# The token weights' matrix in two transfers, x of k=0 between them, and the first step of token weights in two parts

## The chip, the cores and the metric

The kernel runs on the eight cores of one Trainium2 chip, one batch row on each core and the same weights on all; the cores exchange nothing. The metric is the device time of one launch in microseconds, set by the slowest core. Within a core the engines run queues of their own: TensorE (PE; PEld is its weight load), VectorE (DVE), ScalarE (ACT), GpSimd (POOL) and SyncE (SP), which issues nearly all transfers. They meet at semaphores only.

## The reference

One block of a vision tower. A token step with a factored weight builds the hidden rows, a class token is put in front, and then come layer norm with causal attention of 16 heads and layer norm with a routed low-rank feed-forward part, each with a residual. What the change touches is the first line:

```python
# x: (8, 512, 256, 4), weighted_sum: (256, 256), weight: (256, 4)
h = einsum('bhid,oi,od->bho', x, weighted_sum, weight)            # token step
h = concatenate([broadcast_to(cls_tok, ...), h], axis=1)
h = h + attention(layernorm(h), WQ, WK, WV, WO)                   # causal, 16 heads
h = h + ffn(layernorm(h), router_w, router_b, w1, w2, lin2_w, lin2_b)
```

For each of the four d, the weight of the token product is weighted_sum transposed, each column o scaled by weight[o, d]. Per core x is then 1024 rows (i and d) by 512 tokens, contracted over its rows.

## The kernel before, in words

**The order.** A text of letters (WEAVE) sets the order of all steps. Each letter takes the next step of a stream (STREAMS); every engine walks the whole list and does its own share of each step, in that order. A step that waits holds up all steps behind it on that engine.

**The token stage.** The contraction is cut into eight tiles k of 128 rows, two for each d (HT = 2). Matmuls run in a format that holds part of the mantissa, so each operand is split in a high part (_hi, a copy by ScalarE) and a rest (_lo, a subtraction by VectorE), and a product takes three matmuls.

- Row d (letter g, L433): TensorE spreads row d of the small weight over 128 partitions into PSUM. Four warm-up matmuls (L427) come first.
- wtok d (letter w): VectorE multiplies that row with the matrix ws (ws_sb, 256 KB) into wtok, 128x512 (L1092), for both tiles of d at once; ScalarE copies it to wtok_hi (L895).
- rest_w d (letter o): VectorE makes wtok_lo (L1098).
- x k (letter x): ScalarE copies x_raw to x_hi (L899). rest k (letter r): VectorE makes x_lo (L1102).
- tok (letters k for tokens 0 to 255, K for 256 to 511): six matmuls of 128x256 for a tile and half of the tokens (L408). The first tok waits for x_lo of k=0 and for wtok_lo of d=0.

**The transfers.** SP issues ws first (L720), then x of k=0 and of k=1 (L722, 256 KB each), then x for d = 1 to 3 (L724, 512 KB each), then the class token and the weights of the later stages. All go through one queue. ScalarE issues the small row of weights (w_row, 4 KB).

**Later.** shift (L1186 to L1189 on VectorE) takes the row maxima of the scores together with those of the class token, four times; cst (L1157) is the reduction into cs that it reads.

Of the kernel before, what the change touches and what calls it, by code (L numbers as in the profile page):

```python
# [12 lines left out]
ALU = mybir.AluOpType  # L13
ACT = mybir.ActivationFunctionType
AX_X = mybir.AxisListType.X
F32 = mybir.dt.float32
# [4 lines left out]
P = 128  # L21
B, S, IN, DD = 8, 512, 256, 4
# [4 lines left out]
HT = D // P  # L27
# [57 lines left out]
def ffn(p):  # L85
# [19 lines left out]
    "g": [("warm", 4), ("row", 0), ("row", 1), ("row", 2), ("row", 3)],  # L105
    "D": [("fill",)] * 40,
    "P": [("pad",)] * 40,
    "w": [("wtok", d) for d in range(DD)],
    "o": [("rest_w", d) for d in range(DD)],
    "x": [("x", k) for k in range(KX)],  # L110
    "r": [("rest", k) for k in range(KX)],
    "k": [("tok", 0, k) for k in range(KX)],
# [12 lines left out]
    "f": [("seed", 0)] + FFN_A[:-1] + FFN_B[:1] + FFN_A[-1:] + [("store", 0), ("seed", 1)] + FFN_B[1:] + [("store", 1)],  # L125
}
WEAVE = """
gggwxwogxx rgxowKrxkr worrrxxkxk krrhouKkkk lukzKKKzhl uKKzzKljzj jzhljuujjc
qhcqjjlmhm hcmqqmvsmm mAvmAlmAam amsmchlmcm acAAmhamaa aAmAsamamA ahcaamaBaa
aaBamaBamc ammhaBBmbb BbbmbabsaB BbaBBabbaB BabblBBblb baaBBbbabb bbbbblabbf  # L130
bbbMbMfbMb MMfbfMbffM bfMffbffbf bfbfffffff ffffffffff ffffff
"""


# [20 lines left out]
PVS = [s for s in SCHEDULE if s[0] == "pv"]  # L155
DIAG = [s for s in EXPS if s[3] >= 2 * s[1]]

class Ring:  # L160
# [49 lines left out]
def build(nc, xT, cls_tok, wrow, wsT, wqk, wv, wo, rw, rb, w1, w2, lw, lb, out):  # L210
    ctx = ExitStack()
    with ctx:
# [3 lines left out]
        def sem(name):  # L216
            return ctx.enter_context(nc.semaphore(name))
# [76 lines left out]
        def ring(name, banks):  # L294
# [3 lines left out]
        mids = ring("mids", (double[0][:, 0, :], double[0][:, 1, :]))  # L298
        tok_sums = (bank[2], bank[3])
        ffn_sums = ((double[1][:, 0, :], double[1][:, 1, :]), (bank[2], bank[3]))  # L300
        tok_w, cls_in, wqk_in_s, wv_in_s, w1_in_s, small_in, w2_in, lw_in = (
            sem(n) for n in ("tok_w", "cls_in", "wqk_loaded", "wv_loaded", "w1_loaded", "small_in", "w2_in", "lw_in"))

        wrow_in, row_full, ones_set, warm_set = sem("wrow_in"), sem("row_full"), sem("ones_set"), sem("warm_set")
        x_in = [sem(f"x_in{i}") for i in range(KX // 2 + 1)]
        consts, dve_step = sem("consts"), sem("dve_step")
        identb_ready, va_set, vcls_set = (sem(n) for n in ("identb_ready", "va_set", "vcls_set"))
# [64 lines left out]
        def x_rows(d):  # L372

            return xT[IN * d:IN * (d + 1), :].rearrange("(p a) t -> p a t", a=HT)

        def row_bank(d):
            return (bank[0][:, 0:D], bank[1][:, 0:D], double[0][:, 1, 0:D], double[1][:, 0, 0:D])[d]

        def half_tiles(p):
            return (2 * p, 2 * p + 1)  # L380
# [21 lines left out]
        def _(pe):  # L402
# [30 lines left out]
                T.matmul(row_bank(d), ones_row[0:1, :], w_row[0:1, d, :], start=True, stop=True, skip_group_check=True).then_inc(row_full, 1)  # L433

            def tok(pair, k):
                pe.wait_ge(wtok_split, k // HT + 1)
                pe.wait_ge(x_split, k + 1)
                for t in (2 * pair, 2 * pair + 1):
                    ins = three(tok_sums[pair][:, D * (t % 2):D * (t % 2 + 1)], ((x_hi, wtok_hi), (x_hi, wtok_lo), (x_lo, wtok_hi)),
                                lambda a: a[:, k, t * P:(t + 1) * P], lambda b: b[:, k, :], k == 0 and t % 2 == 0, k == KX - 1)  # L440
                if k == KX - 1:
                    ins.then_inc(tok_full, 1)
# [274 lines left out]

        @block.sync
        def _(sp):
            sp.dma_start(ws_sb[:, :, :], wsT.rearrange("(p a) o -> p a o", a=HT)).then_inc(tok_w, 16)  # L720
            for k in range(HT):
                sp.dma_start(x_raw[:, k, :], x_rows(0)[:, k, :]).then_inc(x_in[k], 16)  # L722
            for d in range(1, DD):
                sp.dma_start(x_raw[:, HT * d:HT * (d + 1), :], x_rows(d)).then_inc(x_in[d + 1], 16)  # L724
            sp.dma_start(hn[:, CLS, :], cls_tok).then_inc(cls_in, 16)
            sp.dma_start(wqk_in[:, :, :], wqk.rearrange("(k p) n -> p k n", p=P)).then_inc(wqk_in_s, 16)
            sp.dma_start(wv_in[:, :, :], wv.rearrange("(k p) n -> p k n", p=P)).then_inc(wv_in_s, 16)
            sp.dma_start(w1_in[:, :, :], w1.rearrange("(k p) n -> p k n", p=P)).then_inc(w1_in_s, 16)
            sp.dma_start(wo_sb[:, :, :], wo.rearrange("(k p) n -> p k n", p=P)).then_inc(small_in, 16)
            sp.dma_start(rw_sb[:, :, :], rw.rearrange("(k p) n -> p k n", p=P)).then_inc(small_in, 16)  # L730
            sp.wait_ge(rb_cleared, 1)
            sp.dma_start(rb_sb[0:NE, :], rb[0:1, :].rearrange("a e -> e a")).then_inc(small_in, 16)
            sp.dma_start(lb_sb[:, :], lb).then_inc(small_in, 16)

            def h(pair):
                if pair:

                    sp.wait_ge(tok_full, 2)
                    sp.dma_start(w2_raw[:, :, :], w2.rearrange("(c p) f -> p c f", p=P)).then_inc(w2_in, 16)
                    sp.dma_start(lw_raw[:, :, :], lw.rearrange("(c p) n -> p c n", p=P)).then_inc(lw_in, 16)  # L740

            def shifted(p, hh):

                general.taken(sp, ("shift", p, hh))
                for e in range(2):
                    sp.dma_start(qs[ROWS * e + ROW_M:ROWS * e + ROW_M + 2, PAIRS * hh:PAIRS * (hh + 1), HALF * p:HALF * (p + 1)].bitcast(F32),
                                 mT[HH * e:HH * (e + 1), p, hh, :]).then_inc(shift_in[p][hh], 16)

            def store(p):
                for o in range(HT):  # L750
                    sp.wait_ge(out_ready, HT * p + o + 1)
                    c0 = WIDE * p
                    sp.dma_start(out[o * P:(o + 1) * P, c0:c0 + columns(p)], outT[:, o, 0:columns(p)]).then_inc(stored, 16)

            does = {"h": h, "shifted": shifted, "store": store}
            for kind, *args in SCHEDULE:
                if kind in does:
                    does[kind](*args)
            sp.wait_ge(stored, 2 * HT * 16)
# [103 lines left out]
        def _(act):  # L863
# [26 lines left out]
                        ins = A.activation(blocks[:, which, :, :, k, :], heads, ACT.Copy)  # L890
                    ins.then_inc(pick_set, 1)

            def wtok_step(d):
                act.wait_ge(wtok_ready, d + 1)
                A.activation(wtok_hi[:, HT * d:HT * (d + 1), :], wtok[:, d % 2, :, :], ACT.Copy).then_inc(wtok_hi_ready, 1)  # L895

            def x(k):
                act.wait_ge(x_in[x_load(k)], 16)
# [141 lines left out]
        def _(dve):  # L1040
# [42 lines left out]
            def zc1():  # L1083
                normalise(variances("cls1"), CLS, 1)

            def wtok_step(d):
                if d == 0:
                    dve.wait_ge(tok_w, 16)
                dve.wait_ge(row_full, d + 1)
                if d >= 2:  # L1090
                    dve.wait_ge(wtok_split, d - 1)
                V.tensor_tensor(wtok[:, d % 2, :, :], row_bank(d).rearrange("p (a o) -> p a o", a=1).broadcast_to([P, HT, D]), ws_sb[:, :, :],  # L1092
                                ALU.mult).then_inc(wtok_ready, 1)

            def rest_w(d):
                tiles = slice(HT * d, HT * (d + 1))
                dve.wait_ge(wtok_hi_ready, d + 1)
                V.tensor_tensor(wtok_lo[:, tiles, :], wtok[:, d % 2, :, :], wtok_hi[:, tiles, :].bitcast(F32), ALU.subtract).then_inc(wtok_split, 1)  # L1098

            def rest(k):  # L1100
                dve.wait_ge(x_hi_ready, k + 1)
# [75 lines left out]

            def shift(p, hh):

                for qt in half_tiles(p):  # L1180
                    for u in max_units(qt, hh)[-2:]:
                        scores.taken(dve, u)
# [137 lines left out]
```

## Time and profile before

| | us |
|---|---|
| median of 3 runs (149.14, 150.56, 150.68) | 150.56 |
| the profiled execution | 150.77 |
| its span, core 3, the slowest | 149.0 |
| spans of the eight cores | 145.5 to 149.0 |
| TensorE busy on core 3 | 136.1 (91%) |
| VectorE busy on core 3 | 91.7 (61%) |
| ScalarE busy on core 3 | 76.9 (52%) |

The profile shows one execution on its slowest core. Its times count from the first instruction of the span, and the launch adds what lies between the span and the execution's time. Matmuls overlap, so TensorE's busy time is not a measure of its work; how far apart two matmuls start is. In square brackets behind an instruction stand the idle time of its engine ahead of it and, behind an arrow, what ended it. A row of several instructions (x2) gives the start of the first and the time to the end of the last.

### The profile page before, as it was taken

To read this page: it belongs to the slowest core of one execution; us is meant where nothing else is said; L and a number is where in the kernel's file an instruction comes from. 1 tells how busy PE (TensorE), PEld (TensorE's weight loads), DVE (VectorE), ACT (ScalarE), POOL (GpSimd) and SP (SyncE) were. 2 spreads that over 40 slices of the span, in tenths; PEclk is the share of its full clock that TensorE was granted. 3 is DMA by queue.
4 is the path that set the end of the run, shared out by engine and by line. 5 is a ranking of instruction groups with operands and counts; after the bars stand their busy time and mean duration, and the time that the engine had idled before them with its cause. 6 is when DMAs were issued, how large, how long until landed. Compare 5 with 4: busy or idle time off the path is not lost.

```text
span 149.0 us, 2806 instructions; the slowest of 8 cores (145.5 to 149.0 us)
## 1 busy us (share of the span) xinstructions
PE 136.1 (91%) x1061; PEld 105.8 (71%) x1061; DVE 91.7 (61%) x210; ACT 76.9 (52%) x143; POOL 42.5 (29%) x61
## 2 busy tenths in 40 slices
PE   6879998878979799999998989999999999999992
PEld 2579997756637474545565547668898989999991
DVE  4597967755684927989899536556386547311220
ACT  2676434647735145576874686571804435453342
POOL 6500321003090129745111331994010250000000
PEclk9999999996899969999999999999999999999999
DMA  4899400997000000000000000000000000020002
GB/s 84 223 302 333 153 4 2 319 281 244 4 0 0 7 0 4 7 0 4 0 4 0 4 4 0 0 4 2 0 0 4 0 0 0 4 71 0 0 2 70
DMA packets 4767, 7.99 MB, mean 54 GB/s; under 512 B 721, under 2 KB 2961, under 8 KB 4754
## 3 DMA queue, kind: packets, MB, share of 16 engines
q1 hardware_dynamic: 4752, 7.81, 17.1%
q8 instruction: 8, 0.13, 0.4%
q14 instruction: 5, 0.04, 0.1%
q10 hardware_dynamic: 2, 0.00, 0.0%
HBM read 7.22 MB, written 0.53 MB: 52 GB/s over the span
## 4 chain that ended last, share of the span: by engine, by line
PE 71%; DVE 15%; DMA 5%; ACT 2%; issue 2%; SPq 1%; POOL 0%; ACTq 0%; DVEq 0%
PE bank L408 35%; PE double L408 10%; DVE top L1176 10%; PE bank L599 5%; PE bank L415 5%; PE double L580 5%; DMA x_raw<-in_x 4%; PE double L561 3%; PE double L481 3%; PE bank L532 2%; PE double L557 2%; DVE ks L1140 2%; DMA qs<-mT 1%; ACT pt L961 1%; DVE raw L1268 1%
## 5 line engine op out<-in xcount | busy, mean ns | idle before, releaser
L1176 DVE TENSOR_REDUCE top<-double 128x2 f32<-128x768 f32 (+3 forms) x22 | 24.1, 1123 | 6.3 <-PE double L561 6.2
L961 ACT ACTIVATE pt<-double 128x1024 f32<-128x1024 f32 (+1 forms) x24 | 20.5, 881 | 13.6 <-PE double L580 13.3
L1275 DVE TENSOR_TENSOR g_lo<-g,g_hi 128x258 fp32r<-128x258 f32 (+1 forms) x16 | 6.8, 424 | 16.4 <-ACT g_hi L1022 14.0
L844 POOL TENSOR_SCALAR_AFFINE_SELECT pt<-pt 128x512 f32<-128x512 f32 x16 | 10.2, 647 | 18.8 <-ACT pt L961 18.8
L408 PE MATMUL bank<-tT_hi,w_hi 128*128 128x258 f32 (+1 forms) x48 | 14.1, 294 | 0.2
L776 POOL TENSOR_TENSOR rstd<-veps,minus_half 128x2 f32<-128x2 f32 (+1 forms) x6 | 4.8, 804 | 31.2 <-DVE veps L1061 31.2
L408 PE MATMUL bank<-tT_lo,w_hi 128*128 128x258 f32 (+1 forms) x48 | 13.5, 282 | 0.0
L408 PE MATMUL bank<-tT_hi,w_lo 128*128 128x258 f32 (+1 forms) x48 | 13.5, 281 | 0.0
L408 PE MATMUL bank<-wtok_hi,x_hi 128*128 128x256 f32 x32 | 10.6, 331 | 1.3 <-DVE x_lo L1102 1.3
L599 PE MATMUL bank<-pt,va 128*32 128x256 f32 (+1 forms) x192 | 11.6, 351 | 0.0
L580 PE MATMUL double<-qs,ks 64*128 64x256 f32 (+1 forms) x96 | 10.2, 312 | 1.3 <-DVE top L1176 0.8
L580 PEld LDWEIGHTS double<-qs,ks 64*128 64x128 f32 x96 | 7.0, 190 | 5.6 <-issue 2.8
L561 PE MATMUL double<-ks,qs 64*128 64x128 f32 (+3 forms) x64 | 10.9, 388 | 0.0
L408 PE MATMUL bank<-wtok_lo,x_hi 128*128 128x256 f32 x32 | 10.2, 320 | 0.0
L408 PE MATMUL bank<-wtok_hi,x_lo 128*128 128x256 f32 x32 | 10.2, 318 | 0.0
L796 POOL TENSOR_TENSOR w_lo<-w_raw,w_hi 128x512 fp32r<-128x512 f32 x8 | 10.1, 1281 | 0.3 <-ACT w_hi L878 0.3
L408 PEld LDWEIGHTS bank<-tT_hi,w_hi 128*128 128x128 f32 x48 | 9.0, 188 | 0.7 <-DVE raw L1268 0.6
L408 PEld LDWEIGHTS bank<-tT_lo,w_hi 128*128 128x128 f32 x48 | 9.1, 189 | 0.0
L408 PEld LDWEIGHTS bank<-tT_hi,w_lo 128*128 128x128 f32 x48 | 9.1, 189 | 0.0
L408 PEld LDWEIGHTS bank<-wtok_hi,x_hi 128*128 128x128 f32 x32 | 7.4, 231 | 2.0 <-issue 2.0
L557 PE MATMUL double<-maskq,identb 128*128 128x128 bf16 (+2 forms) x44 | 7.3, 247 | 1.6 <-DVE top L1176 0.7
L481 PE MATMUL double<-parts,pick 64*128 64x512 f32 x32 | 5.7, 461 | 2.4 <-DVE ks L1140 1.1
(193 smaller groups left out, 351.3 us busy)
## 6 DMA issues: line engine op xcount, KB each, us to landing
w_raw<-in_w SPq DMA_DIRECT2D x1, 2048.0 KB, 10.9
x_raw<-in_x SPq DMA_DIRECT2D x3, 512.0 KB, 9.7
lw_raw<-in_lw SPq DMA_DIRECT2D x1, 1024.0 KB, 13.4
x_raw<-in_x SPq DMA_DIRECT2D x2, 256.0 KB, 5.6
wqk_in<-in_wqk SPq DMA_DIRECT2D x1, 512.0 KB, 10.9
w_in<-in_w SPq DMA_DIRECT2D x1, 512.0 KB, 11.6
out_h<-outT SPq DMA_DIRECT2D x2, 129.0 KB, 2.0
ws_sb<-in_ws SPq DMA_DIRECT2D x1, 256.0 KB, 3.3
```

Source lines behind the costliest of these rows:

```text
L408: ins = T.matmul(ps, lhs(a), rhs(b), start=first and i == 0, stop=last and i == len(products) - 1, skip_group_check=True)
L415: ins = T.transpose(dst(ps), src, ident[0:n, 0:n])
L481: ins = T.matmul(ps[:, u, :], pick[rows_of(u), which, b, :], parts[rows_of(u), part, tile, :], start=(part == 0), stop=(part == 1))
L557: T.matmul(ps[:, e, 0:w * n].rearrange("p (h n) -> p h n", h=w)[:, :, n - P:n], identb[:, :], maskq[:, :].rearrange("p (a n) -> p a n", a= ...
L561: ins = T.matmul(ps[:, e, i * n:(i + 1) * n], qs[rows_of(e), s0 + i, qt * P:(qt + 1) * P], ks[rows_of(e), s0 + i, 0:n], start=False, stop= ...
L580: ins = T.matmul(ps[:, e, i * n:(i + 1) * n], ks[rows_of(e), 2 * g + i, kt * P:(kt + 1) * P], qs[rows_of(e), 2 * g + i, q0:q0 + n], start= ...
L599: ins = T.matmul(ps[32 * j:32 * j + 32, q0:HALF], va[:, kt, 4 * g + j, :], pt[:, slot, e, i * n:(i + 1) * n], start=(kt == 0), stop=last, ...
L796: G.tensor_tensor(cut(rest), cut(loaded), cut(high).bitcast(F32), ALU.subtract).then_inc(w_part if part == 0 else w_split, 1)
L844: G.affine_select(out=tiles, in_=tiles, compare_op=ALU.is_ge, fill=0.0, base=0, pattern=[[0, 2], [0, 2], [1, P]], channel_multiplier=-1).t ...
L961: A.activation(pt[:, u % PT_SLOTS, :, 0:n], ps[:, :, 0:n], ACT.Exp, scale=DK ** -0.5).then_inc(free, 1)
L1176: V.tensor_reduce(dst, ps[:, :, 0:w * n].rearrange("p e (s n) -> p e s n", s=w), AX_X, ALU.max).then_inc(free, 1)
L1275: V.tensor_tensor(g_lo[:, slot, 0:n], g[:, slot, 0:n], g_hi[:, slot, 0:n].bitcast(F32), ALU.subtract).then_inc(g_lo_ready, 1)
```

## The change

ws goes in two transfers, one for each tile (a = 0, 1), each with a semaphore of its own, and x of k=0 is issued between them. wtok of d=0 and wtok_lo of d=0 become two steps each, on VectorE and on ScalarE, for one tile (128x256); the other d keep whole steps. tok of k=0 then waits for the first part of wtok_lo, tok of k=1 for the second. The order text gets one w and one o more. Besides, shift waits for the semaphore of its cst.

```diff
-    "w": [("wtok", d) for d in range(DD)],
-    "o": [("rest_w", d) for d in range(DD)],
+    "w": [("wtok", 0, 0), ("wtok", 0, 1)] + [("wtok", d, None) for d in range(1, DD)],
+    "o": [("rest_w", 0, 0), ("rest_w", 0, 1)] + [("rest_w", d, None) for d in range(1, DD)],
...
-gggwxwogxx rgxowKrxkr worrrxxkxk krrhouKkkk lukzKKKzhl uKKzzKljzj jzhljuujjc
+gggwwxwoog xxrgxowKrx krworrrxxk xkkrrhouKk kklukzKKKz hluKKzzKlj zjjzhljuuj
...
+def token_part(d, a):
+    if a is None:
+        return slice(HT * d, HT * (d + 1)), slice(0, HT), d + 1
+    return slice(a, a + 1), slice(a, a + 1), a
...
             def tok(pair, k):
-                pe.wait_ge(wtok_split, k // HT + 1)
+                pe.wait_ge(wtok_split, k + 1 if k < HT else k // HT + 2)
...
         def _(sp):
-            sp.dma_start(ws_sb[:, :, :], wsT.rearrange("(p a) o -> p a o", a=HT)).then_inc(tok_w, 16)
             for k in range(HT):
+                sp.dma_start(ws_sb[:, k, :], wsT.rearrange("(p a) o -> p a o", a=HT)[:, k, :]).then_inc(tok_w[k], 16)
                 sp.dma_start(x_raw[:, k, :], x_rows(0)[:, k, :]).then_inc(x_in[k], 16)
...
-            def wtok_step(d):
-                act.wait_ge(wtok_ready, d + 1)
-                A.activation(wtok_hi[:, HT * d:HT * (d + 1), :], wtok[:, d % 2, :, :], ACT.Copy).then_inc(wtok_hi_ready, 1)
+            def wtok_step(d, a):
+                tiles, own, n = token_part(d, a)
+                act.wait_ge(wtok_ready, n + 1)
+                A.activation(wtok_hi[:, tiles, :], wtok[:, d % 2, own, :], ACT.Copy).then_inc(wtok_hi_ready, 1)
...
-            def wtok_step(d):
+            def wtok_step(d, a):
+                tiles, own, n = token_part(d, a)
                 if d == 0:
-                    dve.wait_ge(tok_w, 16)
+                    dve.wait_ge(tok_w[a], 16)
                 dve.wait_ge(row_full, d + 1)
                 if d >= 2:
-                    dve.wait_ge(wtok_split, d - 1)
-                V.tensor_tensor(wtok[:, d % 2, :, :], row_bank(d).rearrange("p (a o) -> p a o", a=1).broadcast_to([P, HT, D]), ws_sb[:, :, :],
+                    dve.wait_ge(wtok_split, d)
+                V.tensor_tensor(wtok[:, d % 2, own, :], row_bank(d).rearrange("p (a o) -> p a o", a=1).broadcast_to([P, own.stop - own.start, D]), ws_sb[:, own, :],
                                 ALU.mult).then_inc(wtok_ready, 1)
-            def rest_w(d):
-                tiles = slice(HT * d, HT * (d + 1))
-                dve.wait_ge(wtok_hi_ready, d + 1)
-                V.tensor_tensor(wtok_lo[:, tiles, :], wtok[:, d % 2, :, :], wtok_hi[:, tiles, :].bitcast(F32), ALU.subtract).then_inc(wtok_split, 1)
+            def rest_w(d, a):
+                tiles, own, n = token_part(d, a)
+                dve.wait_ge(wtok_hi_ready, n + 1)
+                V.tensor_tensor(wtok_lo[:, tiles, :], wtok[:, d % 2, own, :], wtok_hi[:, tiles, :].bitcast(F32), ALU.subtract).then_inc(wtok_split, 1)
...
             def shift(p, hh):
+                general.taken(dve, ("cst", p))
```

On SP's queue, at the head of the program, the transfers stood like this before (ws_sb is the matrix of token weights, x_raw the input; 128x512 is 256 KB).

```order
L720 DMA ws_sb<-in_ws 128x512
L722 DMA x_raw<-in_x 128x512 x2
L724 DMA x_raw<-in_x 128x1024 x3
L725 DMA hn<-in_cls_tok 128x256
L726 DMA wqk_in<-in_wqk 128x2x512
```

And with the change:

```order
L729 DMA ws_sb<-in_ws 128x256
L730 DMA x_raw<-in_x 128x512
L729 DMA ws_sb<-in_ws 128x256
L730 DMA x_raw<-in_x 128x512
L732 DMA x_raw<-in_x 128x1024 x3
```

The first transfer is cut in two, its second half comes behind x of k=0, and all behind that are one place further back.

On VectorE, where the token stage begins, before (bank and double are the PSUM tiles with the spread rows; in brackets the semaphores that an instruction waits for, tok_w that of ws):

```order
L1092 TENSOR_TENSOR wtok<-bank,ws_sb 128x512 [waits row_full,tok_w,dve_step]
L1092 TENSOR_TENSOR wtok<-bank,ws_sb 128x512 [waits row_full]
L1098 TENSOR_TENSOR wtok_lo<-wtok,wtok_hi 128x512 [waits wtok_hi_ready]
L1102 TENSOR_TENSOR x_lo<-x_raw,x_hi 128x512 [waits x_hi_ready]
L1098 TENSOR_TENSOR wtok_lo<-wtok,wtok_hi 128x512 [waits wtok_hi_ready]
```

And with the change:

```order
L1102 TENSOR_TENSOR wtok<-bank,ws_sb 128x256 [waits row_full,tok_w0,dve_step]
L1102 TENSOR_TENSOR wtok<-bank,ws_sb 128x256 [waits row_full,tok_w1]
L1102 TENSOR_TENSOR wtok<-bank,ws_sb 128x512 [waits row_full]
L1108 TENSOR_TENSOR wtok_lo<-wtok,wtok_hi 128x256 [waits wtok_hi_ready] x2
L1112 TENSOR_TENSOR x_lo<-x_raw,x_hi 128x512 [waits x_hi_ready]
```

Two instructions became two halves each, and the second of them waits for the second transfer of ws; wtok of d=1, wtok_lo of d=0 and x_lo of k=0 stand behind it.

On ScalarE, at the same place, before (x_in0 is the semaphore of x of k=0):

```order
L895 ACTIVATE wtok_hi<-wtok 128x512 [waits wtok_ready]
L899 ACTIVATE x_hi<-x_raw 128x512 [waits x_in0]
L895 ACTIVATE wtok_hi<-wtok 128x512 [waits wtok_ready]
L899 ACTIVATE x_hi<-x_raw 128x512 [waits x_in1]
L899 ACTIVATE x_hi<-x_raw 128x512 [waits x_in2] x2
```

And with the change:

```order
L904 ACTIVATE wtok_hi<-wtok 128x256 [waits wtok_ready] x2
L908 ACTIVATE x_hi<-x_raw 128x512 [waits x_in0]
L904 ACTIVATE wtok_hi<-wtok 128x512 [waits wtok_ready]
L908 ACTIVATE x_hi<-x_raw 128x512 [waits x_in1]
L908 ACTIVATE x_hi<-x_raw 128x512 [waits x_in2] x2
```

Both parts of wtok_hi of d=0 stand ahead of x_hi of k=0; the rest of the row is as it was. TensorE's row is the same in both.

## Rows read from the trace of the kernel before

**Rows 1.** Page, head line: the span of the slowest core.

```profile
span 149.0 us, 2806 instructions; the slowest of 8 cores (145.5 to 149.0 us)
```

**Rows 2.** Chain of work that ended last, in order of time: start us, us, what.

```profile
1.25 5.51 DMA x_raw<-in_x
...
6.78 0.64 ACT x_hi L899
...
7.45 0.70 DVE x_lo L1102
...
8.28 12.22 PE bank L408 x78
```

**Rows 3.** Timeline of core 3, VectorE: start us, us, instruction, idle before.

```profile
4.57 1.44 DVE L1092 TENSOR_TENSOR wtok<-bank,ws_sb 128x512 f32<-128x512 f32 x2 [1.54 <-PE bank L433]
...
8.05 0.69 DVE L1098 TENSOR_TENSOR wtok_lo<-wtok,wtok_hi 128x512 fp32r<-128x512 f32 x1
8.66 0.69 DVE L1092 TENSOR_TENSOR wtok<-double,ws_sb 128x512 f32<-128x512 f32 x1
```

**Rows 4.** Timeline of core 3, ScalarE, the same stretch.

```profile
5.29 0.63 ACT L895 ACTIVATE wtok_hi<-wtok 128x512 fp32r<-128x512 f32 x1 [0.28 <-DVE wtok L1092]
6.78 0.63 ACT L899 ACTIVATE x_hi<-x_raw 128x512 fp32r<-128x512 f32 x1 [0.86 <-DMA x_raw<-in_x]
```

**Rows 5.** Transfers by line: count, KB each, median us from issue to landing.

```profile
x_raw<-in_x SPq DMA_DIRECT2D x2, 256.0 KB, 5.6
...
ws_sb<-in_ws SPq DMA_DIRECT2D x1, 256.0 KB, 3.3
```

**Rows 6.** Timeline of core 3, SP's queue: when the transfers are issued.

```profile
0.81 0.37 SPq L720 DMA_DIRECT2D ws_sb<-in_ws  x1
1.25 0.88 SPq L722 DMA_DIRECT2D x_raw<-in_x  x2
```

**Rows 7.** Core 3 by stretches: busy of each engine, granted clock, DMA share, GB/s.

```profile
3.20:5.20 2.00, 1.99 (x5) 1.61 (x6) 0.63 (x1) 1.80 (x7) 1.56 (x9) 1.00 0.70 98
...
7.20:9.20 2.00, 0.92 (x4) 0.95 (x5) 1.75 (x3) 1.54 (x4) 0.00 (x0) 1.00 1.16 338
```

**Rows 8.** Chain of work, later: the two z tiles of 128x256 on VectorE.

```profile
26.19 0.04 DVE z L1067
...
26.52 0.42 DVE z L1067
```

**Rows 9.** Timeline of core 3, ScalarE: a copy of 128x256.

```profile
29.11 0.38 ACT L932 ACTIVATE at<-bank 128x256 f32<-128x256 f32 x1 [0.33 <-PE bank L408]
```

**Rows 10.** Chain of work, just ahead of a shift on VectorE.

```profile
66.42 0.05 DVEq L195
66.47 0.04 issue
```

**Rows 11.** Timeline of core 3, TensorE: matmuls of the token product.

```profile
8.63 0.42 PE L408 MATMUL bank<-wtok_lo,x_hi 128*128 128x256 f32 x1
...
8.85 0.41 PE L408 MATMUL bank<-wtok_hi,x_lo 128*128 128x256 f32 x1
...
14.17 0.28 PE L408 MATMUL bank<-wtok_hi,x_hi 128*128 128x256 f32 x1
...
14.29 0.28 PE L408 MATMUL bank<-wtok_lo,x_hi 128*128 128x256 f32 x1
```

**Rows 12.** Timeline of core 5, TensorE: first matmul, rise of the clock, a wait.

```profile
7.52 0.55 PE L408 MATMUL bank<-wtok_hi,x_hi 128*128 128x256 f32 x1 [0.86 <-DVE x_lo L1102]
...
10.43 0.29 PE L408 MATMUL bank<-wtok_lo,x_hi 128*128 128x256 f32 x1
...
16.35 0.38 PE L408 MATMUL bank<-wtok_hi,x_hi 128*128 128x256 f32 x1 [0.77 <-DVE wtok_lo L1098]
```

**Rows 13.** Spans and mean granted clock by core.

```profile
core 3: 149.0 us, clock 0.977
core 4: 145.5 us, clock 1.000
```

## What I predict, and how I come to it

> **What bounds the kernel now.** I read the span first, then the chain of work that ended last, then the first 24 us engine by engine. The page and the chain are those of core 3, the slowest of the profiled execution: 149.0 us of a reported 150.77 us, so 1.77 us lie outside the span [rows 1]. The median of the runs shown is 150.56 us, 0.21 us below that execution.
>
> The chain begins with a transfer. x of k=0, issued second on SP's queue, lands after 5.51 us, at 6.76. ScalarE then makes x_hi (start 6.78), VectorE makes x_lo (start 7.45), and TensorE starts the token product at 8.28. From there it runs without a break for 12.22 us and 78 matmuls [rows 2]. So each tenth by which that first matmul moves can reach the end: nothing on the slowest core catches it up before 20.5 us.
>
> What has slack matters as much. The weight side is early: VectorE starts the first two wtok at 4.57 and is done with them by 6.01 [rows 3]. ScalarE finishes wtok_hi of step 0 at 5.92 and stands idle 0.86 us until x lands [rows 4]. The matrix ws, 256 KB, landed at 4.1 (issued 0.81, 3.3 us to landing) [rows 5, 6].
>
> **The change part by part.**
>
> *The transfers.* Before, ws (256 KB) stands in front of x k=0 (256 KB). Now 128 KB of ws, x k=0, the other 128 KB of ws, x k=1. So x k=0 is the last of 384 KB instead of 512, and the second half of ws is the last of 512 KB, the place in the byte order that x k=0 had. When does that place land? The rate is 98 GB/s in 3.2 to 5.2 us and 338 in 7.2 to 9.2 [rows 7]: there is a slow stretch between ws (4.1) and x k=0 (6.76), and x k=1 follows some 0.7 us behind (issue 1.69; the two have a median of 5.6 us, the first 5.5, so the second 5.7, which is 7.4) [rows 2, 5]. If the slow stretch is one of time, 512 KB still end at 6.76. If it belongs to the first reads of x, then x k=0 ends 128 KB earlier (0.38 us at 338 GB/s) and the half of ws behind it fills that gap: 6.76 again. I take 6.76 for the second half of ws. Bounds: without any slow stretch it lands one 256 KB transfer (0.78 us at 338 GB/s) after 4.1, at 4.9; with a second such pause, 1.9 us (2.66 minus 0.78), at 8.6, which would put the time 1.9 us above the forecast.
>
> One more transfer is issued, 0.44 us of SP's queue by half of the row of two (0.88). All issues behind it come that much later. x k=1 lies queued from 1.69 to 7.4, so this is hidden; without that cover it would cost 0.44 us [rows 5, 6].
>
> *Who waits for the second half.* This is the point of the sum. On VectorE the second part of wtok step 0 now waits for it, and queued behind that instruction are wtok of step 1, both parts of wtok_lo of step 0, and then x_lo of k=0, in this order. On ScalarE the second part of wtok_hi stands ahead of x_hi of k=0. So x of k=0 can land early and nothing is done with it. The first matmul needs x_lo, and x_lo needs all of VectorE's row to go by.
>
> The durations: 128x512 on VectorE starts every 0.60 us (8.05, 8.66) [rows 3]; 128x256 every 0.33 us and takes 0.42 (the two z tiles, 26.19 and 26.52) [rows 8]. Counting from 6.78, as x_hi does now (0.02 after the landing): second part of wtok 0.33, wtok of step 1 0.60, two parts of wtok_lo 0.33 each, which is 1.59, so x_lo starts at 8.37 instead of 7.45. ScalarE's branch is shorter: 0.42 for the part of wtok, 0.38 for the part of wtok_hi, by another 128x256 copy [rows 9], and 0.63 for x_hi [rows 4], gives 8.21. From the start of x_lo to the first matmul 0.83 us as before (7.45 to 8.28). First matmul: 9.20, **0.92 us later**. In short: 1.59 us of VectorE's work that had been done under the wait for x is now done after it, in place of the 0.67 us between the starts of x_hi and x_lo.
>
> Behind that point nothing differs: the order on VectorE from x_lo of k=0 on, and on TensorE from the first matmul on, is the same, so the later waits move along. That the product of k=0 now needs only the first part of wtok_lo is worth nothing, as x_lo comes after both. Two halves cost VectorE 0.06 us more than a whole (2 x 0.33 against 0.60), twice; it is in the sum.
>
> *The wait added to shift.* VectorE now also waits for its own reduction into cs, which stands several instructions ahead of shift in its queue. The price is one waiting instruction more: before shift the chain shows one such, 0.05 us and a gap of 0.04 [rows 10]. Four shifts, one on the chain: +0.09; 0 to 0.36.
>
> *What the later start is worth.* Core 3 runs its first matmuls of the product 0.21 us apart and, from 14.17 on, 0.12 apart: the lower level of the clock (1.2 GHz) and then the higher (2.4 GHz) [rows 11], though the granted clock of these stretches stands as 1.00 [rows 7]. If the rise moves along with the start, the delay costs 0.92 us. If the rise keeps its time, work that would have run at half speed runs at full, and it costs half, 0.46. If a core's rise comes later by more than its start, it costs more: core 3 rose 5.9 us after its first matmul of the product, core 5 2.9 us (7.52 to 10.43) [rows 12]. A core that goes from the short to the long interval pays 0.46 plus half of 3.0. I take the middle, 0.92, as the time is that of the slowest of eight cores whose rises are spread.
>
> Sum: 149.0 + 0.92 + 0.09 = 150.0 us of span, 151.8 with what lies outside it, less 0.21 to the median: **151.6 us**, 0.7% slower.
>
> **A rule to weigh.** Core 3's x k=0 took 5.51 us from issue [rows 2]. The Trainium skill (DMA: Bandwidth & Descriptors, "Anatomy of one DMA") fits a transfer as about 2.0 us plus bytes by 436 GB/s, measured on another issuing path. By that, an estimate, 512 KB from the first issue at 0.81 would be there at 4.0, for ws and for x k=0 in either order. The trace has 6.76 for those bytes, so it disagrees by 2.7 us here, and the sum goes by the trace.
>
> **The rivals.**
>
> *The second half of ws lands early, and the kernel gets faster.* The pause hits only x's early rows and does not hold what is behind. The two orders break even when that half lands at 5.84 (6.76 minus 0.92). At the bound, 4.9, VectorE is held by nothing but itself, the first matmul starts 2.42 us later (1.59 + 0.83), at 7.3, and the time is 150.56 - 0.96 + 0.09 = 149.7. For it: 338 GB/s is reached once the slow stretch is over. Against: that half lies behind x k=0 on one queue, and what lies behind x k=0 now came 0.7 us after it, not before. By the fit of the Trainium skill (DMA: Bandwidth & Descriptors, "Anatomy of one DMA") that half would be there at 4.0, before VectorE needs it, so the page speaks for this rival; the trace of x k=0 speaks against.
>
> *The rise of the clock keeps its time on the slowest core:* half the price, 150.56 + 0.46 + 0.09 = 151.1. For it: core 3's rise lies 5.9 us behind its start, far enough that a later start need not move it.
>
> *The rise comes late:* 150.56 + 0.46 + 1.5 + 0.09 = 152.6. For it: TensorE's idle stretch ahead of the product grows by 0.92 us, and the two intervals of 2.9 and 5.9 us exist side by side in one execution. Against: a core with an early rise waits for data later (core 5 waits 0.77 us at 16.35 [rows 12]), which takes back part.
>
> *It doesn't show.* The cores' spans run from 145.5 to 149.0, and the slow ones have the lower mean clock, 0.977 against 1.000 [rows 13]: which core is slowest is set by clock, not by the first 10 us. The time would be 150.6.
>
> **How the numbers follow.** Forecast (151.3 to 151.9): 0.45. Half price: 0.17. Late rise: 0.18, with a second pause of the queue in it. Early half: 0.10. Nothing: 0.10. The predicted time is the first, 151.6. About 1% is what a measurement of this kernel can tell from no change; 1% slower is 152.07, which the late rise passes and little of the forecast: 0.22. 1% faster is 149.05, which even the early half reaches only with luck: 0.05. Within 1%: 0.73. The range runs from 150.0, which leaves out most of the early half, to 152.9, which takes in the late rise.
>
> **What would show each step.** In the changed profile: the second part of wtok should start near 6.8, with a wait for ws ahead of it, and x_hi of k=0 should no longer start at the landing of x but behind wtok_hi. The first matmul of the product should stand near 9.2. x k=0 should be there by about 6.4 and lie unused. Had the second part of wtok started before 5.8, the first matmul would come before 8.28 and the forecast's sign would be wrong. If the first matmul is at 9.2 and the time has not grown, the steps to the start hold and the carrying to the end fails.

## The result, and the profile after

The changed kernel takes a median of 153.1 us (4 runs, 151.39 to 154.73) beside 150.62 for the kernel before; the ratio of the two kernels is 1.0138, 95% interval 1.0082 to 1.0194. A second series, twelve runs beside others of before, gave 1.0087 [1.0054, 1.012], median 152.13. So it is slower by about 1%, where 0.7% was forecast; the range to 152.9 holds the second median and misses the first by 0.2. Ratios and the mean spans below are those of undisturbed executions alone (152.53 us on average in the first series), and as the profiled one, of 154.73 us, is not among them, only its first 24 us are read, in which the granted clock is 1.00.

The page's head line, as [rows 1], and the chain of work that ended last, as [rows 2] (start us, us, what):

```profile
span 153.0 us, 2813 instructions; the slowest of 8 cores (147.0 to 153.0 us)
```

```profile
1.70 6.45 DMA ws_sb<-in_ws
8.17 1.02 DVE wtok L1102 x2
...
10.61 11.96 PE bank L416 x78
```

The chain no longer begins with x of k=0 but with the second half of ws, which lands at 8.15 on core 5. The 78 matmuls behind the start of the product take 11.96 us, against 12.22: nothing behind that start has changed much, only the start is later. The stretch in full, timelines of the same core, VectorE, ScalarE and TensorE, as [rows 3, 4, 11]:

```profile
4.23 0.42 DVE L1102 TENSOR_TENSOR wtok<-bank,ws_sb 128x256 f32<-128x256 f32 x1 [1.21 <-PE bank L441]
8.17 1.02 DVE L1102 TENSOR_TENSOR wtok<-bank,ws_sb 128x256 f32<-128x256 f32 x2 [3.52 <-DMA ws_sb<-in_ws]
9.11 0.75 DVE L1108 TENSOR_TENSOR wtok_lo<-wtok,wtok_hi 128x256 fp32r<-128x256 f32 x2
9.78 0.68 DVE L1112 TENSOR_TENSOR x_lo<-x_raw,x_hi 128x512 fp32r<-128x512 f32 x1
```

```profile
8.63 0.42 ACT L904 ACTIVATE wtok_hi<-wtok 128x256 fp32r<-128x256 f32 x1 [3.32 <-DVE wtok L1102]
8.96 0.61 ACT L908 ACTIVATE x_hi<-x_raw 128x512 fp32r<-128x512 f32 x1
```

```profile
10.61 0.55 PE L416 MATMUL bank<-wtok_hi,x_hi 128*128 128x256 f32 x1 [3.96 <-DVE x_lo L1112]
```

VectorE is done with the first part of wtok at 4.65 and then stands for 3.52 us in front of the second, with everything else of its row behind it. ScalarE stands 3.32 us behind that, and x_hi, whose operand has long landed, starts after wtok_hi without a wait for a transfer of its own. From the start of the second part to the first matmul it is 2.44 us. The transfers, as [rows 5, 7] (the second block: us, busy of PE, PEld, DVE, ACT, POOL, granted clock, DMA share, GB/s):

```profile
x_raw<-in_x SPq DMA_DIRECT2D x2, 256.0 KB, 6.6
...
ws_sb<-in_ws SPq DMA_DIRECT2D x2, 128.0 KB, 4.5
```

```profile
3.20:5.20 2.00, 2.00 (x6) 1.53 (x6) 0.42 (x1) 1.99 (x8) 1.56 (x9) 1.00 0.49 52
5.20:7.20 2.00, 1.45 (x4) 0.63 (x2) 0.00 (x0) 0.11 (x1) 0.82 (x2) 1.00 0.94 299
```

The slow stretch is still there, and slower: 52 GB/s on this core against 98 on core 3 before, and as the mean of the eight cores 90 against 157. So x of k=0 gains nothing from the 128 KB less that stand ahead of it.

One core is no measure of the others. Over the eight cores of each profiled execution the first matmul of the product starts at a mean of 7.92 us before (7.47 to 8.41) and 9.78 with the change (9.13 to 10.61), +1.86; in the profile of the second series 9.45, +1.53. The second part of wtok starts at a mean of 7.34 (6.70 to 8.17). x of k=0 landed at a mean of 6.40 before (x_hi starts on it at 6.42) and 6.71 after. Such a mean differs from one execution to the next: the four kernels here that issue ws in one transfer ahead of x (before, steps alone, shift's wait twice) have x of k=0 at 5.83 to 6.40 and x_hi of k=0 at 6.21 to 6.42, so a difference of 0.3 us between two executions says little.

### The profile page after: what moved, and what is told of

It is laid out like the page before. It is cut to its first block, busy times and chain, and to the rows that moved or that the text cites. A ratio compares the mean times of both kernels' runs of the same rounds, so it can differ in the third digit from the quotient of the medians.

```text
span 153.0 us, 2813 instructions; the slowest of 8 cores (147.0 to 153.0 us)
## 1 busy us (share of the span) xinstructions
PE 135.7 (89%) x1061; PEld 105.6 (69%) x1061; DVE 91.5 (60%) x212; ACT 76.8 (50%) x144; POOL 42.5 (28%) x61
## 3 DMA queue, kind: packets, MB, share of 16 engines
q1 hardware_dynamic: 4896, 7.81, 17.4%
## 4 chain that ended last, share of the span: by engine, by line
PE 68%; DVE 15%; DMA 7%; issue 2%; ACT 2%; SPq 1%; POOL 0%; ACTq 0%; DVEq 0%
PE bank L416 34%; PE double L416 9%; DVE top L1186 8%; PE bank L607 5%; PE double L588 5%; PE bank L423 5%; DMA ws_sb<-in_ws 4%; PE double L569 3%; PE double L489 2%; DMA qs<-mT 2%; PE bank L540 2%; DVE ks L1150 2%; PE double L565 2%; ACT pt L970 1%; SPq L754 1%
```

## The experiments

**Theory.** VectorE's order makes x_lo of k=0, and so the product, wait for the second half of ws; that half lands even later than x of k=0 did; and the delay of the start reaches the end nearly one to one. **Rivals:** the split steps or the wait in shift cost the time; the loss is one of clock; the place of the half in the byte order alone sets the price. In every experiment I read the mean start of the first matmul over the eight cores of the profiled execution ("start"), what TensorE waits after it within the product (mean over the cores), the mean start of the last matmul of the token product ("last matmul"), the mean span of the cores over the comparison runs, and the ratio to before:

```
                     start   later waits   last matmul   mean span    ratio   95% interval
before                7.92      0.12          22.27         146.85
the change            9.78      0.00          23.95         148.78      1.0138  1.0082 to 1.0194
the change again      9.45      0.00          23.70         148.49      1.0087  1.0054 to 1.0120
steps alone           7.81      0.15          22.25         147.13      1.0003  0.9966 to 1.0041
shift's wait          7.84      0.42          22.45         146.63      0.9945  0.9911 to 0.9980
shift's wait again    7.74      0.11          22.04         146.76      0.9982  0.9945 to 1.0019
transfers alone       9.82      0.00          24.03         148.62      1.0133  1.0082 to 1.0185
half last             9.92      0.00          23.88         148.88      1.0151  1.0120 to 1.0181
x first               7.87      0.99          23.52         148.11      1.0079  1.0030 to 1.0127
halves together       9.10      0.10          23.43         147.86      1.0020  0.9978 to 1.0062
halves by rows        8.94      0.22          23.48         147.99      1.0084  1.0054 to 1.0113
ws on ScalarE         9.99      0.00          24.09         148.59      1.0171  1.0113 to 1.0229
held issues           7.18      0.75          23.06         147.56      1.0046  1.0008 to 1.0084
held to ws            7.73      0.27          22.79         147.06      1.0021  0.9977 to 1.0064
```

**Steps alone.** The changed kernel with ws in one transfer again.

```diff
+            sp.dma_start(ws_sb[:, :, :], wsT.rearrange("(p a) o -> p a o", a=HT)).then_inc(tok_w[0], 16)
             for k in range(HT):
-                sp.dma_start(ws_sb[:, k, :], wsT.rearrange("(p a) o -> p a o", a=HT)[:, k, :]).then_inc(tok_w[k], 16)
                 sp.dma_start(x_raw[:, k, :], x_rows(0)[:, k, :]).then_inc(x_in[k], 16)
...
-                    dve.wait_ge(tok_w[a], 16)
+                    dve.wait_ge(tok_w[0], 16)
```

> ws goes in one transfer ahead of x, as before; the first step stays in two parts on each engine, in the order of the changed kernel, and shift keeps its added wait. My theory (the price comes from the second half of ws landing behind x of k=0, with VectorE's and ScalarE's queues held by it): ws is there at about 4.1 us, both parts of wtok run before x lands, the first matmul of the token product starts within 0.1 us of before (7.9 us as the mean over the eight cores), and the time is that of before within 0.3%. Rival (the split steps and their waits cost by themselves): about 1% slower, as the changed kernel.

1.0003 [0.9966, 1.0041], start 7.81. The halved steps and shift's wait cost nothing that shows: here they run under the wait for x.

**Transfers alone.** The kernel before, whole steps, with the changed order of transfers.

```diff
-            sp.dma_start(ws_sb[:, :, :], wsT.rearrange("(p a) o -> p a o", a=HT)).then_inc(tok_w, 16)
             for k in range(HT):
+                sp.dma_start(ws_sb[:, k, :], wsT.rearrange("(p a) o -> p a o", a=HT)[:, k, :]).then_inc(tok_w, 16)
                 sp.dma_start(x_raw[:, k, :], x_rows(0)[:, k, :]).then_inc(x_in[k], 16)
...
-                    dve.wait_ge(tok_w, 16)
+                    dve.wait_ge(tok_w, 2 * 16)
```

> The transfers of the changed kernel (half of ws, x of k=0, the other half, x of k=1) with the whole steps of the kernel before, which wait for both halves; shift without the added wait. My theory: the first wtok starts when the second half lands (about 7.3 us as the mean over the cores), then two wtok and one wtok_lo of 0.6 us each and 0.83 us follow, so the first matmul comes 2.6 us after that landing, at about 9.9 us, and the time is 1.2% to 1.6% above before. Rival (the steps cost, not the transfers): within 0.3% of before.

1.0133 [1.0082, 1.0185], start 9.82. VectorE of its slowest core:

```profile
7.71 1.29 DVE L1092 TENSOR_TENSOR wtok<-bank,ws_sb 128x512 f32<-128x512 f32 x2 [4.68 <-DMA ws_sb<-in_ws]
```

```profile
10.54 0.55 PE L408 MATMUL bank<-wtok_hi,x_hi 128*128 128x256 f32 x1 [3.88 <-DVE x_lo L1102]
```

The transfers carry the whole loss. The split of the step does not save the start, as x_lo stands behind both parts either way. It does shorten the way to it: from the first wtok that waits for the second half to the first matmul it is 2.83 us here (7.71 to 10.54) and 2.44 with the split. That the two starts agree to 0.04 us is chance, as the second half landed at a mean of 6.91 in this execution and 7.32 in that of the changed kernel. On core 2 it landed here at 4.73.

**x first.** The changed kernel with x of k=0 and the first part of wtok_lo ahead of the second parts in the order text.

```diff
-gggwwxwoog xxrgxowKrx krworrrxxk xkkrrhouKk kklukzKKKz hluKKzzKlj zjjzhljuuj
+gggwoxrwwo gxxgxowKrx krworrrxxk xkkrrhouKk kklukzKKKz hluKKzzKlj zjjzhljuuj
```

> The changed kernel with its transfers, but x of k=0 and the first part of wtok_lo stand ahead of the second parts on both engines, so that nothing of the first tile waits for the second half of ws. My theory: the first matmul follows the landing of x of k=0 by 1.5 us again; that landing was 6.7 us as the mean over the cores in the changed kernel, so the first matmul is at 8.2 us against 7.9 before and 9.8 in the changed kernel, and the time is 0.2% to 0.4% above before. If x of k=0 landed 128 KB earlier than before (6.0 us), it would be 0.2% below before. Rival (the start of the product does not set the time): about 1.4% slower as the changed kernel.

The start is back at 7.87, so it was the order on VectorE and ScalarE that held x of k=0. But the time is still 1.0079 [1.003, 1.0127]. VectorE, ScalarE and TensorE of core 0, the slowest:

```profile
7.86 0.69 DVE L1112 TENSOR_TENSOR x_lo<-x_raw,x_hi 128x512 fp32r<-128x512 f32 x1 [2.09 <-ACT x_hi L908]
8.47 1.02 DVE L1102 TENSOR_TENSOR wtok<-bank,ws_sb 128x256 f32<-128x256 f32 x2
...
10.18 0.69 DVE L1108 TENSOR_TENSOR wtok_lo<-wtok,wtok_hi 128x512 fp32r<-128x512 f32 x1 [0.36 <-ACT wtok_hi L904]
10.79 0.68 DVE L1102 TENSOR_TENSOR wtok<-double,ws_sb 128x512 f32<-128x512 f32 x1
11.39 1.28 DVE L1112 TENSOR_TENSOR x_lo<-x_raw,x_hi 128x512 fp32r<-128x512 f32 x2
```

```profile
12.22 0.55 PE L416 MATMUL bank<-wtok_hi,x_hi 128*128 128x256 f32 x1 [0.62 <-DVE x_lo L1112]
```

The work on the weights that stood ahead of x_lo of k=0 now stands ahead of x_lo of k=1, and TensorE runs dry for 0.62 us there, 0.99 on the mean of the cores. The stall has moved by one tile; I had not expected that much of it. The mean granted clock of these comparison runs is higher than that of before, 0.998 against 0.992, but it does not show the first stretch of the product, where it stands at 1.00 while the matmuls start at the interval of the lower level. On core 0 the interval falls from 0.21 us (1.2 GHz) to 0.12 (2.4 GHz) only at 16.20:

```profile
15.78 0.41 PE L416 MATMUL bank<-wtok_lo,x_hi 128*128 128x256 f32 x1
15.99 0.38 PE L416 MATMUL bank<-wtok_hi,x_lo 128*128 128x256 f32 x1
16.20 0.29 PE L416 MATMUL bank<-wtok_hi,x_hi 128*128 128x256 f32 x1
16.33 0.28 PE L416 MATMUL bank<-wtok_lo,x_hi 128*128 128x256 f32 x1
```

That is 7.5 us after its first matmul, where the eight cores of before have 2.9 to 5.9. Four cores have the stall of 0.62 us and the rise 7.1 to 7.9 us after the start; the other four have the rise at 3.7 us and a stall of 1.36. Either way the last matmul is late, by 1.25 us on the mean, and the mean span grows by 1.26.

**Halves together.** Both halves of ws ahead of x, with the split steps.

```diff
             for k in range(HT):
                 sp.dma_start(ws_sb[:, k, :], wsT.rearrange("(p a) o -> p a o", a=HT)[:, k, :]).then_inc(tok_w[k], 16)
+            for k in range(HT):
                 sp.dma_start(x_raw[:, k, :], x_rows(0)[:, k, :]).then_inc(x_in[k], 16)
```

> The changed kernel, but the second half of ws goes right behind the first, ahead of x of k=0. Both halves are there by about 4.2 us, so the queue price of 0.92 us is gone. What is open is why the second half landed some 0.9 us later in the changed kernel than x of k=0 did before, at the same place in the byte order. If one more transfer or its 1 KB rows cost that, x of k=0 lands at 7.3 instead of 6.4 us (means over the cores) and the time is about 0.6% above before; if the slow stretch only belongs to the time at which it comes, x of k=0 lands at 6.4 to 6.5 and the time is that of before within 0.2%.

The bytes ahead of x of k=0 are those of before, yet x_hi of k=0 starts at a mean of 7.60 instead of 6.42, and the first matmul at 9.10. The ratio, 1.002, hardly shows it; the mean span of the cores does (+1.0). The reported time is that of the slowest core, and here the two measures disagree. What follows is the delay of 1.2 us: by one transfer more, or by the smaller pieces that a cut by tiles makes of each row.

**Halves by rows.** The kernel before, with ws cut by rows, so that the pieces stay whole.

```diff
-            sp.dma_start(ws_sb[:, :, :], wsT.rearrange("(p a) o -> p a o", a=HT)).then_inc(tok_w, 16)
+            for q in range(2):
+                rows = slice(64 * q, 64 * (q + 1))
+                sp.dma_start(ws_sb[rows, :, :], wsT.rearrange("(p a) o -> p a o", a=HT)[rows, :, :]).then_inc(tok_w, 16)
...
-                    dve.wait_ge(tok_w, 16)
+                    dve.wait_ge(tok_w, 2 * 16)
```

> The kernel before with ws in two transfers back to back ahead of x, cut by rows (64 rows of 2 KB each), not by tiles (128 rows of 1 KB each, as in the run of both halves together, where x of k=0 landed at a mean of 7.57 us against 6.42 before). Theory A (one transfer more delays what is behind it): x of k=0 lands near 7.5 here too and the first matmul comes near 9.0. Theory B (more and smaller packets delay it): the packets are the same as before, x of k=0 lands near 6.4, the first matmul near 7.9 and the time within 0.2% of before.

Theory A: x_hi of k=0 at a mean of 7.44, start 8.94, time 1.0084 [1.0054, 1.0113]. ScalarE of core 6, the slowest:

```profile
7.98 0.63 ACT L901 ACTIVATE x_hi<-x_raw 128x512 fp32r<-128x512 f32 x1 [1.16 <-DMA x_raw<-in_x]
```

So one transfer more on the queue, with the same bytes in the same pieces, delays what is behind it by 1.0 us. The rate between 3.2 and 5.2 us, as the mean of the cores, is 105 GB/s here and 86 with both halves together, 157 before. SP also issues x of k=0 later, at 2.05 us here and 1.71 with both halves together, against 1.25; how much of the delay comes from that, and how much from the queue, these runs do not separate. The Trainium skill (DMA: Bandwidth & Descriptors, "Rules for kernel authors") advises against two transfers to disjoint halves of the partitions, as both run on the same engines; this run agrees, and puts 1.0 us on it at this place.

**Half last.** The changed kernel, the second half of ws behind x of k=1.

```diff
             for k in range(HT):
-                sp.dma_start(ws_sb[:, k, :], wsT.rearrange("(p a) o -> p a o", a=HT)[:, k, :]).then_inc(tok_w[k], 16)
+                if k == 0:
+                    sp.dma_start(ws_sb[:, k, :], wsT.rearrange("(p a) o -> p a o", a=HT)[:, k, :]).then_inc(tok_w[k], 16)
                 sp.dma_start(x_raw[:, k, :], x_rows(0)[:, k, :]).then_inc(x_in[k], 16)
+                if k == 1:
+                    sp.dma_start(ws_sb[:, k, :], wsT.rearrange("(p a) o -> p a o", a=HT)[:, k, :]).then_inc(tok_w[k], 16)
```

> The changed kernel with one transfer moved further: the second half of ws goes behind x of k=1. Theory (the place of that half on SP's queue sets the start of the product, and the delay reaches the end): in the changed kernel x of k=1 landed behind the second half on the same queue, so the half now takes that place, some 0.7 us later, the first matmul of the product moves from a mean of 9.78 us over the eight cores to about 10.5, and the time grows by 0.3 to 0.7 us (0.2 to 0.5%) over the changed kernel, which is 1.6 to 2.0% over before. Rival (the loss comes from the number of transfers or from the pause, not from the place): the start stays near 9.8 and the time at 1.4% over before.

Start 9.92, only 0.14 later, not 0.7; 1.0151 [1.012, 1.0181]. The forecast of the start misses, but the run does not refute the place. The half landed 1.48 us behind x of k=0, against 0.61 and 1.10 in the two executions of the changed kernel, so the place does count. But x of k=0 itself came earlier in this execution, at a mean of 5.98 against 6.71 (5.89 in the second series), and the two nearly cancel. Against the second series the start is 0.47 later.

**ws on ScalarE's queue.** The kernel before, with ws on a queue of its own.

```diff
-            sp.dma_start(ws_sb[:, :, :], wsT.rearrange("(p a) o -> p a o", a=HT)).then_inc(tok_w, 16)
...
             act.dma_start(w_row[0:1, :, :], wrow[0:1, :, :]).then_inc(wrow_in, 16)
+            act.dma_start(ws_sb[:, :, :], wsT.rearrange("(p a) o -> p a o", a=HT)).then_inc(tok_w, 16)
```

> The kernel before with ws issued by ScalarE behind its small row, so that x of k=0 is the first transfer of SP's queue. Theory A (the pause between 3.3 and 5.2 us is one of time and takes whatever is in flight): 512 KB still end at about 6.4 and the first matmul stays within 0.3 us of 7.9, as either operand alone holds it up. Theory B (the pause belongs to one queue): ws and x of k=0 land side by side by 5.2, the first matmul comes 0.5 to 1.5 us earlier and the time falls by 0.3 to 0.8%.

Neither: 1.0171 [1.0113, 1.0229], start 9.99. VectorE of core 4, the slowest:

```profile
9.11 1.29 DVE L1092 TENSOR_TENSOR wtok<-bank,ws_sb 128x512 f32<-128x512 f32 x2 [6.08 <-DMA ws_sb<-in_ws]
```

ws, issued 1.35 us into the span, lands behind both x of k=0 and x of k=1, at a mean of 7.08 us. It is the weight side that has the long chain to the first matmul, 2.8 us here, so its transfer must be the early one. By the Trainium skill (DMA: Bandwidth & Descriptors, "Issuing engines are not separate DMA queues") transfers of several issuing engines share the same DMA engines and interleave; the run agrees that a second queue brings nothing.

**Shift's wait, twice.** The kernel before with this edit alone.

```diff
             def shift(p, hh):
 
+                general.taken(dve, ("cst", p))
```

> The kernel before with one part of the change alone: shift waits for the semaphore of its cst. Theory: one waiting instruction more on VectorE, four times, of which one lies on the chain, 0.09 us, under 0.1%. Rival: VectorE really stands there for its own reduction each time, up to 0.36 us, 0.24%.

> The kernel before with the wait of shift alone, once more, as its first run came out 0.55% faster than before, interval 0.2 to 0.9%, where 0.06% slower was forecast. Theory A (chance): within 0.2% of before. Theory B (the wait gains something): again 0.3 to 0.8% faster.

0.9945 [0.9911, 0.998], then 0.9982 [0.9945, 1.0019]. It costs nothing; that it gains did not repeat.

**Held issues.** The kernel before; SP issues x of d = 1 to 3 and all behind only when x of k=0 has landed.

```diff
                 sp.dma_start(x_raw[:, k, :], x_rows(0)[:, k, :]).then_inc(x_in[k], 16)
+            sp.wait_ge(x_in[0], 16)
             for d in range(1, DD):
```

> The kernel before with one wait on SP: the transfers of x for d = 1 to 3 and all behind them are issued only when x of k=0 has landed. Theory A (the pause ahead of x of k=0 comes from what is queued behind it): x of k=0 lands near 4.8, one 256 KB transfer behind ws, the first matmul comes about 1.5 us earlier than the mean of 7.92 and the time falls by up to 1%. Theory B (the pause is there whatever stands behind): x of k=0 lands near 6.4 as before, the x of d = 1 comes 1 to 2 us later than its mean of 8.76, near the time at which ScalarE wants it, and the time is 0 to 0.8% longer.

Each theory came half true. As in A, x of k=0 is earlier: x_hi of k=0 starts at a mean of 5.64 instead of 6.42 and the first matmul at 7.18, by half of what A has. As in B, the time is longer, 1.0046 [1.0008, 1.0084]. SP, ScalarE and TensorE of core 1, the slowest:

```profile
5.93 1.27 SPq L725 DMA_DIRECT2D x_raw<-in_x  x3
```

```profile
11.08 1.15 ACT L900 ACTIVATE x_hi<-x_raw 128x512 fp32r<-128x512 f32 x2 [3.48 <-DMA x_raw<-in_x]
```

```profile
12.59 0.55 PE L408 MATMUL bank<-wtok_hi,x_hi 128*128 128x256 f32 x1 [0.98 <-DVE x_lo L1103]
```

With the later transfers held back, x of k=0 is there sooner, by 0.6 to 0.8 us by the start of x_hi. But x of d = 1, issued late, lands at a mean of 9.54 instead of 8.76 (11.06 on this core, 5.1 us after its issue), and TensorE waits for it. The rise of the clock is later too, 6.3 us after the first matmul on the mean of the cores (8.6 on this one), 4.3 before. So the last matmul starts 0.79 us later than before, though the first is 0.74 earlier.

**Held to ws.** The same with a shorter hold.

```diff
+            sp.wait_ge(tok_w, 16)
             for d in range(1, DD):
```

> The kernel before with a shorter hold than in the run of the held issues: SP issues the x of d = 1 to 3 and all behind once ws has landed (about 3.9 us), not once x of k=0 has (5.3). There x of k=0 came 1.1 us earlier than before and the first matmul 0.7 us earlier, but x of d = 1 landed near 10.6 on three cores, TensorE stood about 1 us for it, and the time was 0.46% longer. Theory A (what is queued behind x of k=0 slows it, and a hold of 1.7 us is enough): x of k=0 lands at 4.8 to 5.5, the first matmul comes near 7.2 and x of d = 1 at about 9, before it is missed; the time is 0.2 to 0.6% shorter than before. Theory B (the hold only moves the slow stretch): x of k=0 lands after 6, and the time is within 0.3% of before or longer.

Theory B: start 7.73, 1.0021 [0.9977, 1.0064]. Two cores had x of k=0 by 5.0, the other six at 6.0 to 6.8: the hold moved the slow stretch more than it shortened it (as the mean of the cores 192 GB/s between 3.2 and 5.2 us and 174 in the next 2 us, against 157 and 269 before). So no order of the transfers here beats the kernel before.

**The changed kernel again.**

> The changed kernel itself once more, beside the other kernels of this call. Theory (the start is 1.9 us later and the delay reaches the end): 1.2 to 1.5% slower than before, first matmul of the product at a mean of 9.8 us over the eight cores. Rival (the first result was a chance of few runs, and the price is the 0.6 to 0.7% of the forecast): 0.5 to 0.9%.

1.0087 [1.0054, 1.012], between the two: start 9.45, 0.33 earlier than in the first profile, and mean span 0.29 shorter.

## Why the prediction was right in sign and short in size

- *The second half of ws holds the product, not x of k=0.* Right. The second part of wtok waits for ws on all eight cores, x_hi no longer starts at a landing, and moving x ahead of it (x first) brings the start back to 7.87.
- *2.42 us from there to the first matmul* (1.59 + 0.83). Right: 2.44 on core 5, and 9.78 - 7.34 = 2.44 on the mean.
- *"I take 6.76 for the second half of ws."* This is the term that was mis-sized. I took the half to land at the byte place of x of k=0, so on the mean at 6.42; the second part of wtok starts on it at 7.34, 0.92 later. Core 3, on which the sum was made, has it at 6.93, but core 5 at 8.17 and core 6 at 8.16, and the time is that of the slowest. Bytes were the wrong measure: with the same bytes ahead, one transfer more made x_hi of k=0 start 1.0 us (by rows) and 1.2 us (by tiles) later. The prediction had the issue of one transfer more as hidden, at no price. The upper bound of this term, 8.6, did hold it.
- *Break-even at 5.84.* Not reached on any core; the earliest is 6.70, in the second series 6.12. Only one core of transfers alone, with the same order of transfers, had the half before that, at 4.73, and its first matmul at 7.64. So the early half can happen on a core, but it does not set the time of eight. The mean is far from the 4.0 that the fit of the Trainium skill (DMA: Bandwidth & Descriptors, "Anatomy of one DMA") would give: 7.34 measured.
- *x of k=0 "there by about 6.4".* Roughly: 5.89 to 6.71 in the five executions with the half ahead of it, which is not earlier than the 5.83 to 6.40 of before, though 128 KB less stand ahead of it.
- *"I take the middle, 0.92", that is, one for one.* Right. Over the eleven lines of the table without x first and the two holds, a straight line through start and mean span has a slope of 0.92 us per us (that the forecast's delay is 0.92 us too is a coincidence). For the change itself: +1.86 of start, +1.93 of mean span; in the second series +1.53 and +1.64. The rise of the clock moves along: the interval between matmuls falls from 0.21 to 0.12 us at a mean of 12.25 before and 14.39 with the change, 4.3 and 4.6 us after the first matmul. So it is neither the half price nor the late rise, though the 152.5 of the first series lies at the late rise's 152.6; and "it doesn't show" falls. The three lines left out fit as well once the end of the product is taken: over all fourteen, last matmul and mean span lie on a line with a slope of 1.07, none off by more than 0.4 us. In those three TensorE waits in the middle of the product and the rise comes later, at a mean of 5.5 to 6.3 us after the first matmul, against 4.1 to 4.7 in the other eleven.
- *Shift's wait, +0.09.* Not to be seen; two runs lie at or below before.
- *The sum.* With the measured start in place of 0.92, the forecast's own working gives 150.56 + 1.86 + 0.09 = 152.5 for the first series and 152.2 for the second; the runs that the ratios are made from average 152.5 and 151.9.

What stays open: why the transfers slow down between 3.3 and 5.2 us, and why one transfer more makes it worse. What is queued behind seems to have a part in it (one execution of held issues; the shorter hold gained little), a second queue is no way round it, and the piece size is not needed for it.

## What to carry to other kernels

A half step gains only if what waits for the first half does not stand, on any in-order engine, behind the second half; so look for the first consumer in each engine's row before cutting a transfer. Count transfers ahead of a critical one, not only bytes, and read its landing over all cores, since the slowest sets the time. When a stall is taken away at a head of a queue, find the instruction that the moved work now stands in front of, and read where the stage ends, not only where it starts.

## What the runs showed that I had not expected

One more transfer ahead of x of k=0, bytes unchanged, costs 1.0 to 1.2 us at the head of the program, more than the 0.78 us that 256 KB take at 338 GB/s [rows 7]. A transfer already issued came sooner when those behind it were held back: x_hi of k=0 starts at 5.64 with nothing behind x of k=1 (held issues), 6.21 to 6.42 with the rest queued. And a stall in the middle of the product costs more than its length where it comes with a late rise of the clock: in x first, the four cores that stall 0.62 us have their last matmul 15.9 us after the first, against 14.4 on the mean of the cores before.
